# Warming TensorE from a tile of ones at the start of a recommender kernel

### Which function is being tuned?

```python
e = jnp.stack([tbl_0[ids[:, 0]], ..., tbl_38[ids[:, 38]]], axis=1)      # 1024 x 39 x 16
z0 = jnp.einsum('bid,bjd->bdij', x0, x0).reshape(B, D, F0 * F0)         # x0 = e
cur0 = jax.nn.relu(jnp.einsum('bdk,kl->bld', z0, W0))                   # L = 128
next_h, direct0 = jnp.split(cur0, 2, axis=1)
z1 = jnp.einsum('bid,bjd->bdij', x0, next_h).reshape(B, D, F0 * Fk)
cur1 = jax.nn.relu(jnp.einsum('bdk,kl->bld', z1, W1))
z = jnp.sum(jnp.concatenate([direct0, cur1], axis=1), axis=-1)
h = jnp.concatenate([z, dense_ctx], axis=1)
h = jnp.maximum(h @ W_top1 + b_top1, 0.0)
h = jnp.maximum(h @ W_top2 + b_top2, 0.0)
y = h @ W_top3
```

### What was edited?

VectorE fills a new tile `ones` (128 x 256, fp32) as its first instruction. TensorE waits for that alone, runs 13 fp32 matmuls of 256 columns on it into a bank that nobody uses yet, and then waits for the selection matrices. Two more such matmuls stand between the replications of groups 0 and 1. The eight bf16 matmuls are gone.

```diff
-FIRST_REPS = 2
-WARM_UP = 8
+WARM_UP, WARM_ON = 13, 2
...
+        ones = sb("ones", [P, HS * D], F32)
...
+            nc.vector.memset(ones[:, :], 1.0).then_inc(ones_made, 1)
             nc.vector.memset(parts[:, :, :], 0.0).then_inc(pads_done, 1)
...
+            def warm(times):
+                for i in range(times):
+                    nc.tensor.matmul(acc[:, 3, 0:HS * D], ones[:, 0:P], ones[:, :], start=True, stop=True)
+
+            pe.wait_ge(ones_made, 1)
+            warm(WARM_UP)
             pe.wait_ge(sel_half_in, 16)
-            for i in range(WARM_UP):
-                nc.tensor.matmul(rep[:, GROUP - 1, :], sel_half_sb[:, 0, 0, :],
-                                 sel_half_sb[:, 0, 0:QCOLS // P, :].rearrange("k c m -> k (c m)"), start=True, stop=True)
-            for g in range(FIRST_REPS):
-                replicate(g)
+            replicate(0)
+            warm(WARM_ON)
+            replicate(1)
             for g in range(N):
                 weigh(g)
```

More of the change, by code:

```diff
@@ L204, in program @@
         direct_summed, cur_summed = sem("direct_summed"), sem("cur_summed")
+        ones_made = sem("ones_made")
         mlp_mm, mlp_act, mlp_vec, y_out = sem("mlp_mm"), sem("mlp_act"), sem("mlp_vec"), sem("y_out")
```

### What did one profiled run look like?

One profiled execution on the slowest core, in us unless ns is written; L12 is line 12 of the kernel. 1 busy time (PEld: TensorE's weight loads), 2 busy tenths in 40 slices (PEclk: granted clock), 3 DMA queues, 4 the chain that ended last, 5 costly groups with the idle time before them and its releaser, 6 DMA issues.

```text
span 152.1 us, 1337 instructions; the slowest of 8 cores (148.1 to 152.1 us)
## 1 busy us (share of the span) xinstructions
PE 127.4 (84%) x503; PEld 69.5 (46%) x503; DVE 92.3 (61%) x108; ACT 32.9 (22%) x54; POOL 68.1 (45%) x57
## 2 busy tenths in 40 slices
PE   0080689499999779974999999698999999999984
PEld 0020357386676443541444345244543554556572
DVE  0007351347997875399755589976766697966140
ACT  3000100901101100320300264223022823323031
POOL 0677440244544257352534766066006825767000
PEclk9999556779999999999699999999999999999999
DMA  4882837300000001000000000000000000000000
GB/s 27 222 238 50 250 116 126 128 4 9 4 4 2 2 6 8 9 2 2 4 4 4 4 0 0 0 0 4 0 0 0 0 0 0 0 0 4 0 2 0
DMA packets 3996, 4.71 MB, mean 31 GB/s; under 512 B 1611, under 2 KB 2524, under 8 KB 3990
## 3 DMA queue, kind: packets, MB, share of 16 engines
q1 hardware_dynamic: 2710, 4.30, 10.7%
q0 software_dynamic: 1280, 0.33, 3.0%
HBM read 4.63 MB, written 0.00 MB: 30 GB/s over the span
## 4 chain that ended last, share of the span: by engine, by line
PE 39%; DVE 10%; issue 2%; ACT 2%; DVEq 0%
PE acc L534 23%; DVE z L367 6%; PE acc L552 3%; PE acc L550 3%; PE acc L551 3%; PE rep L491 2%; PE rep L476 2%; PE acc L582 1%; DVE parts L346 1%; PE rep L576 1%; DVE top_cur L421 1%; DVE top_dir L386 1%; ACT z_high L287 1%; PE acc L547 1%; DVE z_high L381 0%
## 5 line engine op out<-in xcount | busy, mean ns | idle before, releaser
L534 PE MATMUL acc<-z,w_sb 128*128 128x256 f32 (+4 forms) x214 | 84.7, 524 | 0.0
L367 DVE TENSOR_TENSOR z<-rep,hidden 128x1024 f32<-128x1024 f32 x40 | 47.4, 1216 | 22.4 <-PE rep L491 10.4
L253 POOL DMA_INDIRECT gathered<-table,rows_at x40 | 40.2, 1004 | 45.6 <-DVE z L367 33.7
L534 PEld LDWEIGHTS acc<-z,w_sb 128*128 128x128 f32 (+2 forms) x214 | 40.5, 202 | 20.7 <-issue 13.4
L270 POOL TENSOR_TENSOR z_low<-z,z_high 128x1024 fp32r<-128x1024 f32 (+1 forms) x13 | 27.8, 2135 | 26.6 <-ACT z_high L287 26.5
L287 ACT ACTIVATE z_high<-z 128x1024 fp32r<-128x1024 f32 (+1 forms) x18 | 15.3, 865 | 53.4 <-DVE z L367 53.4
L367 DVE TENSOR_TENSOR z<-rep,x_copies 117x1024 f32<-117x1024 f32 (+2 forms) x16 | 16.9, 1087 | 14.6 <-PE rep L437 5.5
L550 PE MATMUL acc<-z_high,w_high 128*128 128x512 f32 x25 | 16.2, 649 | 0.0
L559 PE MATMUL rep<-sel_half_sb 128*128 128x512 bf16 x8 | 3.6, 631 | 8.2 <-DMA sel_half_sb<-sel_half 8.2
L552 PE MATMUL acc<-z_low,w_high 128*128 128x512 f32 x25 | 9.8, 394 | 0.0
L551 PE MATMUL acc<-z_high,w_low 128*128 128x512 f32 x25 | 9.8, 392 | 0.0
(11 more groups left out here) (49 smaller groups left out, 68.4 us busy)
## 6 DMA issues: line engine op xcount, KB each, us to landing
w_sb<-w SPq DMA_DIRECT2D x5, 256.0 KB
gathered<-table,rows_at POOLq DMA_INDIRECT x40
sel_half_sb<-sel_half SPq DMA_DIRECT2D x1, 512.0 KB, 6.5
wt_sb<-wt SPq DMA_DIRECT2D x1, 512.0 KB
w_sb<-w_a SPq DMA_DIRECT2D x1, 409.5 KB
w_t<-w_b SPq DMA_DIRECT2D x1, 409.5 KB
sel_sb<-sel SPq DMA_DIRECT2D x1, 256.0 KB
wt_cur<-wt SPq DMA_DIRECT2D x1, 256.0 KB
```

Of the source, the lines that this page charges most:

```text
L253: pool.indirect_dma_start(out=gathered[:, q, turn, :], out_offset=None, in_=table, in_offset=bass.IndirectOffsetOnAxis(ap=rows_at[:, q, tu ...
L367: nc.vector.tensor_tensor(z[0:rows, g % NZ, a:e, 0:width], rep[0:rows, a:e, 0:width], over_tiles(other, e - a), ALU.mult).then_inc(prod_do ...
L534: last = nc.tensor.matmul(out, w, z[0:k, slot, j, 0:width], start=(part == 0 and j == whole[0]), stop=(final and not split and j == whole[ ...
```

### How long did it take before?

| what | value |
|---|---|
| time, median of 3 runs | 153.75 us (153.29 to 154.19) |
| the profiled execution | 153.93 us |
| its span on the slowest core | 152.1 us |
| spans of all cores | 148.1 to 152.1 us |
| PE busy | 127.4 us, 84% of the span |
| DVE busy | 92.3 us, 61% |
| POOL busy | 68.1 us, 45% |
| ACT busy | 32.9 us, 22% |

### What was expected?

The prediction took TensorE, at its lower clock in the first fifth, to be on the path, and the slowest core to add to the time: 153.75 - 1.5 (path) - 1.6 (spread of the cores), or 150.6 us, range 147.4 to 153.3 us.

### Did it help?

The kernel now needs 1.1% less time.

The changed kernel takes 152.47 us (median of 21 runs, 151.10 to 154.71) against 153.75 us (also 21 runs, 153.15 to 154.19): a ratio of 0.9894, with a 95% interval of 0.9873 to 0.9914, which is 1.6 us less (0.0106 x 153.75).

What follows compares the result with a forecast made beforehand.

Steps and rivals of the forecast that it cites:

- two terms, 1.5 and 1.6 us: Forecast savings: 1.5 us net on TensorE's path in the opening, 1.6 us from a smaller spread of the cores.
- The thirteen early matmuls end too soon to hold the clock: At the start: thirteen fp32 matmuls take 6.5 to 13 us, most likely ending several us too early to hold the clock.
- The two matmuls close the 1.32 us in which TensorE idles ahead of the second replication, and the clock rises near 20 us instead of 25 us: Between the first two replications: 1 to 2 us of work fills the idle time, so TensorE runs without gap from 15.5 us.
- This is worth about 1.5 us net on the path: In the opening: twelve records save about 1.5 us, second replication and first weighing 0.7 us, less up to 0.7 us overrun.
- Steadier warming narrows the spread of the cores, for another 1.6 us: Across cores, 148.1 us on the quickest to 152.1 us on the slowest: steadier warming closes 1.6 of these 4.0 us.

### Why was the prediction right?

The main cause of the 1.6 us is the two fp32 matmuls between the first two replications, which bring TensorE's clock to its higher level (2.4 GHz) 4 to 9 us earlier on every core. With these two alone the kernel took 152.24 us (ratio 0.9911, 0.9878 to 0.9944), as much as with the whole change (0.9894); with the thirteen early ones alone it took 153.83 us (1.0037, 1.0011 to 1.0063). The prediction, 150.6 us within 147.4 to 153.3, had the direction and the main mechanism right and the gain about twice too large: 3.15 us against 1.6 us. It gave 0.82 to "faster", which at the usual limit of 2% a gain of 1.1% is not. Of its two terms, 1.5 and 1.6 us, the first came and the second did not.

- *The thirteen early matmuls end too soon to hold the clock.* Right. On all eight cores they brought the higher level at 4.2 to 7.3 us, it fell to the lower one (1.2 GHz) at 11.0 to 14.1 us, and the first replication started at 13.6 to 15.0 us. It took what it took before: 1.91 us for eight matmuls.
- *The two matmuls close the 1.32 us in which TensorE idles ahead of the second replication, and the clock rises near 20 us instead of 25 us.* Right: at 17.5 to 20.8 us, against 24.3 to 27.3 us before. The Trainium skill, page "TensorE: Matmul & The Clock Gate", section "What's actually happening", says that the lower level is the default and sustained activity releases it; the traces agree, since with those two matmuls left out and the early ones kept the clock rose only at 22.7 to 27.0 us.
- *This is worth about 1.5 us net on the path* (1.5 us on the next weighing, 0.7 us on the second replication and the first weighing, less up to 0.7 us of overrun). Right in kind, somewhat too small in size, and on the slowest core right by luck. From the first replication to the third product, whose start sums up the opening, the cores took 12.5 us in the median before, 10.4 us after, and 10.0 us with the two matmuls alone. The next weighing (twelve matmul records) fell from 4.47 to 2.86 us as forecast; the overrun was at most 0.24 us. On the slowest core the third product came 1.45 us earlier, at 25.99 us, close to the forecast. But 1.11 us of that is a first replication that happened to start earlier, at 14.41 against 15.52 us; the change doesn't touch what it waits for, and the median over the cores only moved from 14.9 to 14.7 us. Of the about 2.4 us that this core gained besides, 2.1 us were lost again when its second product started that much after its replication had ended.
- *Steadier warming narrows the spread of the cores, for another 1.6 us.* This step failed; its size had been put down without a row to work it out from. From the quickest to the slowest core it was 4.0 us before (148.1 to 152.1) and 5.1 us after (145.5 to 150.6) in the profiled executions, and over the runs 4.6 to 5.0 us before and 4.9 us after: unchanged. What spreads the cores is when the third product starts (26.3 to 27.9 us before, 24.0 to 27.5 us after, the late second products among the reasons) and how often each core loses the clock behind it. Each such fall costs about 1.75 us (121.2, 123.0 and 124.6 us to the end with none, one and two), and the slowest core had two before and two after. The two matmuls do nothing about the 2.0 us in which TensorE next waits, for the hidden values and the third product. Five of eight cores lost the clock again between 22.7 and 27.7 us, four of them within 1.0 us of the end of that wait and one already after a late second product; before, two did, at 27.7 and 28.8 us. Falls near 71 us went from six cores to two, so the eight falls behind the third product became seven. The mean span of the cores fell by 2.5 us (150.2 to 147.7 us over the runs), that of the slowest core by 1.5 us (152.1 to 150.6 us).

That the falls in that wait held back the rest was shown by filling it with four more matmuls. No core fell any more in the 40 us behind the third product, and the kernel took 150.78 us (four runs, no ratio). With the same filler, the two matmuls and nothing early it took 150.31 us, ratio 0.9793 (0.9758 to 0.9828), about twice the gain of the change, and the distance from the quickest to the slowest core shrank to 3.1 us. What was left on its slowest core was one fall near 68 us. Falls near 70 us had become fewer as well (one core, against four with the two matmuls alone); why the clock falls there was not tested, so how much of the gain is theirs stays open.

### What carries over to other kernels?

Warming counts only if it lasts until shortly before the work: the thirteen early matmuls ended 4.3 to 6.2 us before the first replication and were lost on all eight cores. Find the idle time just ahead of the slow stretch and fill that, and look at the granted clock between the warming and its first use. A clock won earlier can be lost in the next wait, here one of 2.0 us. On eight cores the time is that of the slowest, which is set by when its opening ends and how often its clock falls after that, so count falls per core and don't go by the mean clock. An early gain reaches the end whole if all cores then need the same time to finish, as here 121.2 us plus about 1.75 us a fall.

### What was not expected?

- With the early fp32 matmuls, VectorE got TensorE's signal that a replication had ended (a semaphore increment) late on cores 0 to 3 and never on cores 4 to 7. In the changed kernel the second product, which waits for nothing else, started 0.6, 2.1 and 1.1 us after its replication on cores 0, 1 and 3. With 23 early matmuls in place of 13 the first product came up to 4.0 us late, and what the higher clock won (spans of 144.0 to 146.8 us on cores 4 to 7) was lost on the other die (149.0 to 151.4 us). In the profiles of the kernel before and of the two kernels without early matmuls no second product was more than 0.1 us late. What holds the increments up isn't shown, nor whether it would happen without the profiler.
- The clock's row can read 1.00 before its first recorded change. Before the change cores 4 and 5 have no record ahead of a rise at 26.9 and 26.7 us, and their row reads 1.00 until then. Yet their first replication took 1.91 us and the twelve records 5.49 us, against 1.05 us (the later, equal replication) and 2.86 us at the higher level. With the two matmuls alone three cores have a mean clock of 1.000, and their first replication takes 1.91 us. A full clock at the start is believed only if the durations agree. Two lines of core 4's timeline before the change, then its clock:

```profile
15.24 1.91 PE L437 MATMUL rep<-x_half,sel_half_sb 128*128 128x256 bf16 x8
...
21.32 5.49 PE L534 MATMUL acc<-z,w_sb 117*128 117x256 f32 x12
```

```profile
22.00:24.00 2.00, 2.00 (x6) 1.60 (x5) 0.71 (x1) 0.00 (x0) 0.17 (x1) 1.00 0.61 121
```
